# Ten unread matmuls go to the head of an AdaLN layer's attention stage, sixteen are added around its last output projections

## The chip, the cores and the metric

One Trainium2 chip, eight NeuronCores. Each core runs the same program on one of eight sequences (256 tokens by 256 features) with a full copy of the weights; no core waits for another. The metric is the device time of one execution in microseconds (us), taken on the slowest of the eight cores. One execution was also recorded by the hardware profiler. Below, PE is TensorE, DVE is VectorE, ACT is ScalarE, POOL is GpSimd and SP is SyncE.

## The reference, cut to what matters

```python
mod = (silu(c) @ wmod).reshape(8, 6, 1, 256)          # sa, ca, ga, sb, cb, gb
h = layernorm(x) * (1 + ca) + sa
x = x + ga * attention(h)                              # gated delta rule
h = layernorm(x) * (1 + cb) + sb
x = x + gb * experts(h)                                # 16 experts of width 176, top 4 per token, and a shared one

def attention(x):                                      # 16 key heads of 128, two value heads for each
    qkv = x @ W_qkv.T;  z = x @ W_z.T
    beta = sigmoid(x @ W_b.T)
    decay = exp(-softplus(x @ W_a.T + dt_bias) * exp(A_log))
    q, k, v = causal_conv4(qkv);  k = k / norm(k)
    for t in tokens:                                   # per head
        delta = (v_t - k_t @ S) * beta_t
        S = S * decay_t + outer(k_t, delta)
        o_t = q_t @ S
    return (rmsnorm(o) * norm_w * silu(z)) @ W_out.T
```

`ga` and `gb` are kept at least 0.25 away from zero. All arithmetic is float32 by the reference.

## The kernel before, in words

The kernel has two blocks, `attention_phase` and `experts_phase`. In each, every engine has its own list of instructions, written out by hand, and semaphores tie the lists together. At the end of a block all engines meet: each drains its own work, and none starts the next block before all have (line 119, the end of the block).

Attention handles the 16 key heads in eight units of two heads, and the 256 tokens in two chunks of 128. For each unit the PE projects k, q, v0, v1, z0 and z1 (`project`, lines 396 to 401; each float32 product is made of three matmuls of rounded halves), DVE and ACT convolve, keys are transposed and normalised (`turn`), the decays are spread to all partitions by a matmul (`spread_decay`, line 427) and scanned by DVE (`scan`, line 1518), and a triangular system of 128 tokens is inverted level by level (`start_inverse`, `level`, `update`), solved and read out. At the end of a unit its outputs are normalised by POOL (line 1389), transposed (`turn_outputs`, line 526), gated by DVE (`gate_outputs`, line 1607) and multiplied by W_out into the bank `yacc` (`project_outputs`, line 537). Up to four units are in flight at once; the order on the PE is fixed.

Ahead of unit 0 stand the first modulation (`modulate_first`, line 366: eight matmuls with one column for the shift, eight for the scale, each group after its DMA of `wmod`; the records of one float32 matmul can be several), the transposes of the normalised x (`turn_x`, line 375), the input projection for the decays (`project_decays`, line 383) and unit 0's k. The first chain runs on through the convolutions and the keys' norms to `normalise_keys` (line 1510), then `scan(0, 0)`, which also needs the diagonal from POOL (`decay_starts`, line 1349) and the decays spread by the PE. `spread_decay(0, 0)` waits for the split decays that ACT writes at line 1092.

`keep_busy(times, step, n)` (line 353) issues matmuls of 512 columns on a tile of fp16 zeros, into a bank that nobody reads before the next use overwrites it. The experts block has a function of the same name on other data (line 2165): nine of its matmuls stand ahead of its first transposes (line 2172), three behind them. `keep_busy` waits only where its bank is not free; the default bank, `res1_0` of unit 0, makes no wait.

Behind the last `project_outputs(7, 1, *)` the PE has nothing more in the block. DVE adds the gated attention output to x and takes statistics in two halves (lines 1995 to 1999), and with that the block ends.

Of the kernel before, what the change touches and what calls it, by code (L numbers as in the profile page):

```python
# [111 lines left out]
def attention_phase(nc, k, ins):  # L112
# [6 lines left out]
    with ExitStack() as ctx:  # L119
# [7 lines left out]
        def of(buffers, n):  # L127
            return buffers[n % len(buffers)]
# [69 lines left out]
        def bank(step):  # L198
            return ps[:, place[STEP[step][0]], :]
# [53 lines left out]
        def wait_emptied(eng, step, n):  # L253

            eng.wait_ge(emptied[STEP[step][0]], count(step, n) + 1)

        def wait_free(eng, step, n):

            if count(step, n):
                eng.wait_ge(emptied[STEP[step][0]], count(step, n))  # L260

        def fills(ins, step):
            ins.then_inc(filled[STEP[step][0]], 1)
# [88 lines left out]
        def _(pe):  # L352
            def keep_busy(times, step="res1_0", n=0):
                wait_free(pe, step, n)
                for _ in range(times):
                    pe.matmul(bank(step), zeros[:], zeros[:].unsqueeze(1).broadcast_to([P, 4, P]),
                              start=True, stop=True)

            def modulate_first(w):

                if w == 0:
                    pe.wait_ge(c_silu, 1)
                pe.wait_ge(wmod_in[w], 16)
                for f in range(KH):
                    for h in range(KH):
                        last = pe.matmul(ps_mod[w][:, f:f + 1], wmod[:, w, h, f * P:(f + 1) * P], k.scT[:, h:h + 1],
                                         start=(h == 0), stop=(h == KH - 1))
                last.then_inc(mod_ready, 1)
# [17 lines left out]
            def project(n, step, b):  # L386

                s, which = SPLIT[step]
                out = bank(step)[:, b * T:(b + 1) * T]
                if b == 0:  # L390
                    pe.wait_ge(low_done[s], 2 * n + which + 1)
                    wait_free(pe, step, n)
                if (n, step, b) == (0, "k", 0):
                    pe.wait_ge(hh_done, KH)
                for h in range(KH):
                    pe.matmul(out, Wh[s][:, b, h, :], k.hh[:, h, :], start=(h == 0), stop=False)  # L396
                    pe.matmul(out, Wl[s][:, b, h, :], k.hh[:, h, :], start=False, stop=False)  # L397
                if (n, step, b) == (0, "k", 0):
                    pe.wait_ge(hl_done, 1)
                for h in range(KH):  # L400
                    last = pe.matmul(out, Wh[s][:, b, h, :], k.hl[:, h, :], start=False, stop=(h == KH - 1))  # L401
                if b == PER_UNIT - 1:
                    fills(last, step)
# [117 lines left out]
            def turn_outputs(n, c):  # L521
                pe.wait_ge(o_normed[c], n + 1)
                step = f"Ot{c}"
                wait_free(pe, step, n)
                for q in range(4):
                    last = pe.transpose(bank(step)[:, q * P:(q + 1) * P], On[:, 4 * c + q, :], k.ident[:])
                fills(last, step)

            def project_outputs(n, c, b):

                wait_emptied(pe, f"Ot{c}", n)
                if n == 0:
                    pe.wait_ge(y_zeroed, 1)
                pe.wait_ge(of(wo_loaded, n), 16 * (n // 2 + 1))
                for v in range(VPH):
                    q = 2 * b + v
                    last = pe.matmul(yacc[:, c, :], gated[:, c, q * P:(q + 1) * P], of(WO, n)[:, b, v, :],  # L537
                                     start=False, stop=True, skip_group_check=True)
                if b == PER_UNIT - 1:
                    last.then_inc(projected[c], 1)  # L540
# [9 lines left out]
            def modulate(i, h):  # L550

                if (i, h) == (0, 0):
                    pe.wait_ge(k.wmod_rest_in, 16)
                    wait_free(pe, "k", UNITS)
                m = 6 + i
                last = pe.matmul(mod2[:, i:i + 1], k.wmod_rest[:, h, (m - 4) * P:(m - 3) * P],
                                 k.scT[:, h:h + 1], start=(h == 0), stop=(h == KH - 1))
                if (i, h) == (3, KH - 1):
                    last.then_inc(mod2_ready, 1)
# [10 lines left out]
                    last.then_inc(gates_ready, 1)  # L570

            pe.wait_ge(zeroed, 1)
            modulate_first(0)
            modulate_first(1)
            turn_x()
# [10 lines left out]
            keep_busy(7, "res1_0", 0)  # L586
            project(0, "z0", 0)
            project(0, "z0", 1)
            keep_busy(10)
            keep_busy(2, "res1_0", 0)  # L590
            spread_decay(0, 0)
            keep_busy(3, "res1_0", 0)
# [342 lines left out]
            project_outputs(6, 1, 1)  # L935
            project_outputs(7, 0, 0)
            project_outputs(7, 0, 1)
            turn_outputs(7, 1)
            modulate(2, 1)
            modulate(3, 0)  # L940
            modulate(3, 1)
            project_outputs(7, 1, 0)
            project_outputs(7, 1, 1)

        @block.scalar
        def _(act):
# [1455 lines left out]
def adaln_layer(nc, ins, out):  # L2402
    with ExitStack() as ctx:
        def sb(name, shape, dt=mybir.dt.float32):
# [47 lines left out]
        k.tail_loaded, k.wmod_rest_in, k.stored = (  # L2452
            ctx.enter_context(nc.semaphore(n)) for n in ("tail_loaded", "wmod_rest_in", "stored"))
        attention_phase(nc, k, ins)
        experts_phase(nc, k, ins, out)

# [86 lines left out]
```

## Time and profile before

| | us |
|---|---|
| timed runs: median of 3 (lowest, highest) | 387.77 (386.71, 388.09) |
| the profiled execution's own time | 389.31 |
| its span on the slowest core, core 6 | 387.5 |
| spans of all cores, 0 to 7 | 381.5, 383.4, 380.6, 380.9, 381.9, 380.6, 387.5, 384.5 |
| PE busy on core 6 | 359.4 (93% of the span) |
| DVE, ACT, POOL busy on core 6 | 296.0, 262.5, 211.7 |

The span runs from a core's first instruction to its last. A row of the timeline gives start, duration, engine, line, operation and tiles, and in brackets the idle time of the engine before it with what ended it. Matmul ends are modelled, so durations of consecutive matmuls overlap; the step from start to start is the price of one. The granted clock is a share of TensorE's full speed: 1.0 is 2.4 GHz, 0.5 is 1.2 GHz.

### The profile page before, as it was taken

What the parts mean: (1) busy time and instruction counts of PE and PEld (TensorE: products, weight loads), DVE (VectorE), ACT (ScalarE), POOL (GpSimd) and SP (SyncE); (2) the same over time, 40 slices, a digit from 0 to 9 for tenths busy, and PEclk for the clock granted to TensorE, in tenths of its full rate; (3) what the DMA queues carried; (4) which work ended last, traced back from release to release, by engine and by line L of the source; (5) the groups of instructions that cost most, each with busy time, mean ns of one, the idle gap of its engine ahead of it and who ended that gap; (6) DMA issues with size and microseconds to landing.
All of it is one profiled execution on the core that took longest, in us unless ns stands there. A gap on an engine that the chain in (4) does not pass through costs nothing. (4 is left out here: it accounts for less than half of the span.)

```text
span 387.5 us, 9223 instructions; the slowest of 8 cores (380.6 to 387.5 us)
## 1 busy us (share of the span) xinstructions
PE 359.4 (93%) x3406; PEld 318.2 (82%) x3406; DVE 296.0 (76%) x625; ACT 262.5 (68%) x702; POOL 211.7 (55%) x188
## 2 busy tenths in 40 slices
PE   3978799999999999999999999999999679999995
PEld 3546678899999989998999998998868449999895
DVE  3797989989988896997998889787343656566865
ACT  3652775888887887877878787877845043576563
POOL 1365568449445754773784474780122153689744
PEclk9999999999999999999999999999999766999999
DMA  7910140400310340060051028014510089300000
GB/s 184 316 65 3 33 135 0 130 38 3 112 56 2 89 132 3 2 220 2 3 160 61 2 66 230 13 27 147 156 55 2 0 200 313 139 2 3 0 3 27
DMA packets 8684, 30.33 MB, mean 78 GB/s; under 512 B 1920, under 2 KB 2656, under 8 KB 7488
## 3 DMA queue, kind: packets, MB, share of 16 engines
q1 hardware_dynamic: 8352, 29.22, 24.8%
q8 instruction: 28, 0.46, 0.5%
q10 hardware_dynamic: 288, 0.52, 0.4%
q14 instruction: 16, 0.13, 0.1%
HBM read 29.47 MB, written 0.26 MB: 77 GB/s over the span
## 5 line engine op out<-in xcount | busy, mean ns | idle before, releaser
L1362 POOL TENSOR_TENSOR Wl<-W,Wh 128x512 fp32r<-128x512 f32 x48 | 63.2, 1324 | 44.1 <-ACT Wh L959 34.1
L396 PE MATMUL ps<-hh,Wh 128*128 128x256 f32 x192 | 56.7, 317 | 3.3 <-DVE KQ L1497 1.0
L1370 POOL TENSOR_TENSOR U<-Araw,ident 128x512 f16<-128x512 f32 (+1 forms) x32 | 41.0, 1297 | 22.8 <-DVE Araw L1539 22.8
L1014 ACT ACTIVATE XZ<-ps 128x512 f16<-128x512 f32 x80 | 47.1, 601 | 9.3 <-PE ps L473 8.9
L397 PE MATMUL ps<-hh,Wl 128*128 128x256 f32 x192 | 50.2, 284 | 0.0
L1564 DVE TENSOR_TENSOR N<-ps,mlev 128x256 f16<-128x256 f32 x96 | 38.4, 417 | 7.0 <-PE ps L460 6.6
L396 PEld LDWEIGHTS ps<-hh,Wh 128*128 128x128 f32 x192 | 36.7, 191 | 6.8 <-issue 4.8
L1497 DVE SCALAR_TENSOR_TENSOR rawv<-ps,W,rawv 128x255 f32<-128x255 f32 (+2 forms) x96 | 41.6, 474 | 0.8
L401 PE MATMUL ps<-hl,Wh 128*128 128x256 f32 x192 | 38.6, 283 | 0.0
L1022 ACT ACTIVATE Y<-ps 128x512 f32<-128x512 f32 x48 | 28.8, 600 | 13.8 <-PE ps L491 12.5
L397 PEld LDWEIGHTS ps<-hh,Wl 128*128 128x128 f32 x192 | 36.9, 192 | 0.2
L537 PE MATMUL ps<-WO,gated 128*128 128x256 f32 x128 | 35.7, 406 | 0.9 <-DVE gated L1607 0.9
L1384 POOL TENSOR_TENSOR oscale<-omean,half 128x4 f32<-128x4 f32 x16 | 16.9, 1056 | 35.5 <-ACT omean L1054 35.4
L446 PE MATMUL ps<-Y,U 128*128 128x128 f32 x256 | 35.3, 281 | 0.2
L446 PEld LDWEIGHTS ps<-Y,U 128*128 128x128 f32 x256 | 31.5, 192 | 1.0 <-issue 0.6
L959 ACT ACTIVATE Wh<-W 128x512 fp32r<-128x512 f32 x45 | 28.0, 633 | 4.7 <-PE ps L401 4.7
L401 PEld LDWEIGHTS ps<-hl,Wh 128*128 128x128 f32 x192 | 29.9, 192 | 0.0
L2128 PE MATMUL ps_ffn<-hh,Fh 128*128 128x256 f32 x96 | 27.0, 301 | 0.6 <-ACT hh L2241 0.6
L1518 DVE TENSOR_TENSOR_SCAN E<-ps,diagb 128x512 f32<-128x512 f32 x16 | 19.5, 1220 | 10.2 <-PE ps L427 10.2
L2129 PE MATMUL ps_ffn<-hh,Fl 128*128 128x256 f32 x96 | 25.9, 290 | 0.0
L537 PEld LDWEIGHTS ps<-WO,gated 128*128 128x128 f32 x128 | 22.8, 196 | 3.4 <-DVE gated L1607 1.4
L473 PE MATMUL ps<-XZ,N 128*128 128x64 f16 x384 | 25.4, 193 | 0.0
(219 smaller groups left out, 1024.6 us busy)
## 6 DMA issues: line engine op xcount, KB each, us to landing
W<-in_wh SPq DMA_DIRECT2D x7, 1552.0 KB, 9.3
F_rest<-in_fw SPq DMA_DIRECT2D x16, 384.0 KB, 11.4
WO<-in_wo SPq DMA_DIRECT2D x8, 512.0 KB, 4.0
W<-in_fw SPq DMA_DIRECT2D x8, 384.0 KB, 6.3
W<-in_wh SPq DMA_DIRECT2D x1, 1280.0 KB, 9.7
late<-in_wmod_rest SPq DMA_DIRECT2D x1, 1024.0 KB, 5.7
esel<-in_esel SPq DMA_DIRECT2D x1, 528.0 KB, 10.6
On<-in_wmod SPq DMA_DIRECT2D x2, 256.0 KB, 5.0
```

The lines of the kernel that those rows point to most:

```text
L396: pe.matmul(out, Wh[s][:, b, h, :], k.hh[:, h, :], start=(h == 0), stop=False)
L397: pe.matmul(out, Wl[s][:, b, h, :], k.hh[:, h, :], start=False, stop=False)
L401: last = pe.matmul(out, Wh[s][:, b, h, :], k.hl[:, h, :], start=False, stop=(h == KH - 1))
L446: last = pe.matmul(bank(step)[:, q * P:(q + 1) * P], left(q), right(q), start=True, stop=True)
L537: last = pe.matmul(yacc[:, c, :], gated[:, c, q * P:(q + 1) * P], of(WO, n)[:, b, v, :], start=False, stop=True, skip_group_check=True)
L959: act.activation(Wh[s][:], projection_weights(n, step), ACT.Copy).then_inc(high_done[s], 1)
L1014: ins = act.activation(both, bank(step).rearrange("p (w j b) -> p w j b", w=2, b=b), ACT.Copy)
L1022: empties(act.activation(Y[:, 4 * c:4 * c + 4, :].rearrange("p q n -> p (q n)"), bank(step), ACT.Copy), step)
L1362: pool.tensor_tensor(Wl[s][:], projection_weights(n, step), Wh[s][:].bitcast(fp32), ALU.subtract) \
L1370: pool.tensor_tensor(out[:, 4 * c:4 * c + 4, :], Araw[:, c].rearrange("p b v t -> p (b v) t"), k.ident[:].unsqueeze(1).broadcast_to([P, 4, ...
L1497: last = dve.scalar_tensor_tensor(out[:, b, back:T], src[:, b, 0:T - back], tap(n, step, back, b), out[:, b, back:T], ALU.mult, ALU.add)
L1564: empties(dve.tensor_tensor(half(N[b][:], b, g, 0), columns(bank(step)[:, 0:256], b), mask, ALU.mult), step)
```

## The change

A block of ten unread matmuls leaves its place ahead of unit 0's `spread_decay(0, 0)` and is put in front of `modulate_first(0)`, behind the wait for the zeroed tile. Sixteen more are added: one between `project_outputs(7, 0, 1)` and `turn_outputs(7, 1)`, three ahead of `project_outputs(7, 1, 0)`, twelve behind `project_outputs(7, 1, 1)`, as the last PE work of the block. No other engine's list changes, and no DMA.

```diff
             pe.wait_ge(zeroed, 1)
+            keep_busy(10)
             modulate_first(0)
             modulate_first(1)
             turn_x()
@@
             keep_busy(7, "res1_0", 0)
             project(0, "z0", 0)
             project(0, "z0", 1)
-            keep_busy(10)
             keep_busy(2, "res1_0", 0)
             spread_decay(0, 0)
             keep_busy(3, "res1_0", 0)
@@
             project_outputs(7, 0, 0)
             project_outputs(7, 0, 1)
+            keep_busy(1, "Ot1", 7)
             turn_outputs(7, 1)
             modulate(2, 1)
             modulate(3, 0)
             modulate(3, 1)
+            keep_busy(3)
             project_outputs(7, 1, 0)
             project_outputs(7, 1, 1)
+            keep_busy(12)
```

## Rows read from the trace of the kernel before

**Rows 1.** Spans and mean granted clock of three of the eight cores.

```profile
core 0: 381.5 us, clock 1.000
core 6: 387.5 us, clock 0.977
core 7: 384.5 us, clock 0.990
```

**Rows 2.** Page: granted clock in 40 slices of core 6's span.

```profile
PEclk9999999999999999999999999999999766999999
```

**Rows 3.** Windows of core 6: width, busy us (x count) by engine, clock, DMA.

```profile
100.00:200.00 100.00, 99.58 (x1105) 93.39 (x1104) 86.43 (x184) 81.09 (x225) 60.26 (x52) 1.00 0.21 66
...
305.00:310.00 5.00, 2.73 (x7) 1.63 (x6) 2.03 (x5) 0.00 (x0) 0.00 (x0) 0.51 0.00 0
310.00:320.00 10.00, 7.68 (x28) 4.44 (x29) 4.87 (x11) 4.60 (x7) 5.70 (x5) 0.67 0.81 203
320.00:340.00 20.00, 20.00 (x132) 19.02 (x132) 12.18 (x30) 9.85 (x22) 10.05 (x8) 0.86 0.64 215
```

**Rows 4.** The same windows' view for core 0.

```profile
310.00:340.00 30.00, 28.01 (x203) 24.83 (x201) 20.20 (x44) 18.61 (x41) 21.33 (x17) 1.00 0.69 211
```

**Rows 5.** Timeline of core 6's PE from the last transposes to the first experts.

```profile
302.37 0.66 PE L526 MATMUL ps<-ident,On 128*128 128x128 f32 x4 [0.26 <-POOL On L1389]
...
304.50 3.23 PE L537 MATMUL ps<-WO,gated 128*128 128x256 f32 x8 [0.91 <-DVE gated L1607]
310.79 4.00 PE L2165 MATMUL ps_ffn<-N,ident 128*128 128x512 f16 x9 [3.06 <-PEq L119]
314.58 0.98 PE L2172 MATMUL ps_ffn<-ident,ln_xn 128*128 128x128 f32 x4
...
316.80 0.38 PE L2128 MATMUL ps_ffn<-hh,Fh 128*128 128x256 f32 x1 [0.59 <-ACT hh L2241]
...
318.47 0.57 PE L2134 MATMUL ps_ffn<-hl,Fh 128*128 128x256 f32 x2 [0.94 <-DVE hl L2338]
```

**Rows 6.** Timeline of core 0, the same stretch, with DVE's last row of the block.

```profile
304.07 1.99 PE L537 MATMUL ps<-WO,gated 128*128 128x256 f32 x8 [0.91 <-DVE gated L1607]
...
308.36 0.43 DVE L1999 BATCH_NORM_STATS2 ln_stats<-x 128x6 f32<-128x256 f32 x1
...
309.12 2.10 PE L2165 MATMUL ps_ffn<-N,ident 128*128 128x512 f16 x9 [3.06 <-PEq L119]
311.17 0.66 PE L2172 MATMUL ps_ffn<-ident,ln_xn 128*128 128x128 f32 x4
```

**Rows 7.** Timeline of core 6 around unit 0's decays.

```profile
27.03 0.41 ACT L1092 ACTIVATE dsplit<-gated 32x256 bf16<-32x256 f32 x1
...
27.25 2.76 PE L356 MATMUL ps<-zeros 128*128 128x512 f16 x12
...
27.79 2.05 POOL L1349 TENSOR_TENSOR diagb<-ident,tokw 128x512 f32<-128x512 f32 x2 [1.93 <-DVE tokw L1676]
...
28.43 0.67 DVE L1510 TENSOR_TENSOR Ktok<-ps,kscale 128x512 f32<-128x512 f32 x1
...
30.74 1.22 DVE L1518 TENSOR_TENSOR_SCAN E<-ps,diagb 128x512 f32<-128x512 f32 x1 [1.64 <-PE ps L427]
```

**Rows 8.** Timeline of core 0: its first scan.

```profile
30.31 1.22 DVE L1518 TENSOR_TENSOR_SCAN E<-ps,diagb 128x512 f32<-128x512 f32 x1 [1.62 <-PE ps L427]
```

**Rows 9.** Timeline of core 6's head.

```profile
0.82 0.11 DVE L1701 MEMSET zeros<- 128x64 uint32 x1 [0.82 <-PEq L2534]
...
5.63 1.84 PE L366 MATMUL ps<-scT,On 128*128 128x1 f32 x8 [5.63 <-DMA On<-in_wmod]
...
7.83 1.87 PE L366 MATMUL ps<-scT,On 128*128 128x1 f32 x8 [0.36 <-DMA On<-in_wmod]
...
10.44 1.49 PE L356 MATMUL ps<-zeros 128*128 128x512 f16 x3
...
16.75 1.15 ACT L1062 ACTIVATE Wh<-W 128x512 fp32r<-128x512 f32 x2
```

**Rows 10.** Timeline of core 5's first modulation.

```profile
4.60 3.85 PE L366 MATMUL ps<-scT,On 128*128 128x1 f32 x16 [4.60 <-DMA On<-in_wmod]
```

**Rows 11.** DMA issues by line: KB each, median us from issue to landing.

```profile
W<-in_wh SPq DMA_DIRECT2D x1, 1280.0 KB, 9.7
```

## The prediction

> **What bounds the kernel now.** I read the spans of the cores first. All cores do the same work, yet core 6 takes 387.5 us, core 7 384.5 and core 0 381.5, and the mean granted clock falls in the same order: 0.977, 0.990, 1.000 [rows 1]. So the metric is set by whichever core loses most clock. The page says where: on core 6 the clock is full in every slice but a few around four fifths of the span [rows 2]. The windows narrow it down. In 100 to 200 us the PE is busy 99.58 of 100 us at clock 1.00, so the middle is bound by the PE, whose order is fixed. From 305 the clock is 0.51, 0.67 and 0.86 in three stretches [rows 3], while core 0 has 1.00 [rows 4].
>
> Then I laid the timelines of cores 6 and 0 side by side from the last output projections on. From the first of them to the end core 6 takes 387.5 - 304.50 = 83.0 us, core 0 381.5 - 304.07 = 77.4: 5.6 us for the same instructions [rows 1, 5, 6]. It comes in three pieces:
> - the eight records of line 537 take 3.23 instead of 1.99: 1.2;
> - from the first of the nine unread matmuls at line 2165 to the transposes at line 2172 it is 314.58 - 310.79 = 3.8 instead of 311.17 - 309.12 = 2.05: 1.7;
> - from those transposes to the end it is 72.9 instead of 70.3: 2.6.
>
> Ahead of the fall the PE had short work and gaps: 0.26 us until POOL's On, 0.91 us until DVE's gated. Behind the projections come 3.06 us of idle at the meeting of the engines [rows 5], on core 0 as well [rows 6], but there the clock stayed.
>
> Last I read the start, because a gain there is carried through. First scan to end is 381.5 - 30.31 = 351.2 us on core 0 [rows 1, 8]; on core 6 it is 387.5 - 30.74 = 356.8 [rows 1, 7], which is the same once the 5.6 are taken off. Between the first scan and the tail nothing differs between the cores, so what moves that scan moves the end.
>
> **The change, part by part.**
>
> *Ten unread matmuls leave unit 0's decays.* Today twelve run in 2.76 us ahead of `spread_decay(0, 0)` [rows 7]. One costs about 0.216 (twelve starts and a tail), so ten are 2.2 us. The PE starts them at 27.25. The split decays are ready at 27.03 + 0.41 = 27.44, POOL's first half of the diagonal at about 27.79 + 1.03 = 28.8, the normalised keys at 28.43 + 0.67 = 29.10. The scan starts at 30.74, after 1.64 us in which DVE waits for the PE alone. Without the ten the decays are spread by about 28.1, and the scan starts at 29.10, right behind the keys, which are late next. `turn(0, "Kback")` also waits for these keys and then follows at once, and the second scan follows as now. Gain: 1.64 us on the path, 1.62 on core 0. Bounds: 0 if something outside the chain holds the next steps, and at most the 2.2 of the matmuls. I see no outside holder, since the first scan is where the cores differ and 351.2 us later they end, so I take 1.64. The ten also kept the PE occupied; five more unread matmuls, the spread, the transposes and the gram products stay in that stretch. The price if the clock falls there is bounded by what a fall late in the tail cost, 2.6.
>
> *Ten unread matmuls ahead of the first modulation.* The zeroed tile is ready at 0.82 + 0.11 = 0.93; the first modulation starts at 5.63, when its DMA lands [rows 9]. Three unread matmuls of this form take 1.49 us at 10.44, where nine take 2.10 later on [rows 6, 9], so at this point the PE runs at its lower level. A step is (4.00 - 2.10)/9 = 0.21 longer there, about 0.43 [rows 5, 6]; ten take 4.3 and end at 5.2 to 5.3. On core 6 this fits ahead of 5.63 and costs nothing. On core 5 the DMA lands at 4.60 and all sixteen records are bound by the PE [rows 10]: up to 0.7 us late there. But that core ends at 380.6 and is not the slowest, so the metric doesn't see it. If the PE starts the ten a microsecond late, core 6 loses up to 0.7. The other way, if the ten raise the clock early and it is still up at 7.83, the second group's 1.87 us halves: 0.9 gained. If it stays up until the first keys are projected, more comes, down to the next limit: the rest of unit 0's weights, issued near 4.5, lands 9.7 us later at 14.2, and ACT uses it at 16.75 [rows 9, 11], so 2.5 us at the most. Between +0.7 and -2.5 I take 0. On core 6 the modulation begins when its DMA lands, before and after, and between and behind the two groups there is little that would keep the clock up. Both ends stay in the range.
>
> For these first microseconds the profile's granted clock reads full. The Trainium skill ("TensorE: Matmul & The Clock Gate", Part 1 on the HAM clock gate) says the opposite, that the throttled state is the default and activity releases it. By the clock row alone the ten would end at 3.1 and could do nothing; by the rule they end at 5.3 and can raise the clock. The step lengths above side with the rule.
>
> *One unread matmul ahead of the last transposes.* 0.22 us in a gap of 0.26 that POOL's On ends [rows 5]; hidden by POOL. Its bank wait is one that `turn_outputs(7, 1)` has to make anyway. Without the cover it costs 0.22.
>
> *Three ahead of the last projections.* 0.65 us in the gap of 0.91 that DVE's gated ends; hidden by DVE. At the lower level they are 1.3 and cost 0.4. Nothing is late behind them.
>
> *Twelve behind the last projections.* They delay no reader: DVE starts when the projections signal. But the PE now reaches the meeting later. On core 0 the projections end at 304.07 + 1.99 = 306.06, twelve take 2.6 and end near 308.7; DVE is through at 308.36 + 0.43 = 308.79, and the next block starts at 309.12 [rows 6]. So 0.1 us of cover is left and the cost is 0. At the lower level twelve take 5.1, and the meeting moves by 5.1 - 2.7 = 2.4.
>
> *What they do to the clock.* With them the PE has no gap over about 0.3 us from the last transposes to the meeting and 0.5 at it, where it had 0.26, 0.91 and 3.06. That unread zeros hold the clock is shown at unit 0: from 27.25 on the PE had almost only those for five microseconds [rows 7], and the clock stayed full [rows 2]. I take all 5.6 us of core 6. Bounds: 0, if the fall has another cause; 5.6, all there is. The last 2.6 are the least sure. Core 6 recovered and fell again only after the gaps of 0.59 and 0.94 in the experts block [rows 5], which the change doesn't touch. Core 0 passed the same place without a fall, so I count this piece as a consequence, and the other reading as a rival.
>
> **The sum.** Span of the slowest core: 387.5 - 1.64 - 5.6 = 380.3. The profiled execution's own time is 1.8 longer than its span (389.31 - 387.5), so 382.1. The timed median, 387.77, is 1.5 below the profiled run: those executions lost less clock. As the loss is what goes away, both come down to the same level. Forecast 382.1, 1.5% faster.
>
> **The rivals.**
> - *The clock still falls in the experts block on some core.* The gaps of 0.59 and 0.94 remain and core 6 fell after them. Against: core 0 did not. Price 2.6 on a slow-starting core: 384.7; about 383.5 if an early core is hit.
> - *The head gives something too.* The clock comes up during the ten and stays. For: the PE gets four microseconds of steady work there. Against: idle until 5.63 and one-column matmuls follow. 382.1 - 0.9 = 381.2, at the utmost 379.6.
> - *The tail's falls are not prevented*, because they come from something else than the gaps. Then only the scan's 1.64 is left: 387.77 - 1.64 = 386.1.
> - *Slower: unread zeros do not hold the clock.* Then the clock falls at unit 0's decays, 2.6, the tail falls as before, and the added ones run at the lower level: the three cost 0.4, the twelve push the meeting by 2.4. 387.77 - 1.64 + 2.6 + 0.4 + 2.4 = 391.5. It decides from the point where the clock is already low at the last projections. Against it stands the full clock over unit 0's unread matmuls.
>
> **How the numbers follow.** Forecast 0.52 (own range 381 to 383.5), clock falls in the experts block 0.22, head gains 0.12, tail not held 0.10, slower 0.04. A change of this kernel can be told from none at about 0.5%, 1.9 us. The first three are faster: 0.86; the fourth is within 0.5%: 0.10; the last is slower: 0.04. The range goes from 380.0, part of the head's gain, to 385.8, above a fall in the experts block and short of an unheld tail.
>
> **What would show it.** (1) The first scan starts 1.6 us earlier on every core, its idle time before it near zero. (2) Granted clock 1.00 on all cores from 300 to 310 us; the eight records of line 537 in 1.99, the nine of line 2165 in 2.10. (3) The idle before line 2165 near 0.5 us, and DVE's last row still ahead of it by 0.33. (4) First scan to end 351.2 on most cores. (5) The first modulation on core 6 still ended by its DMA. The prediction is wrong if a core shows a low clock at line 537, if the scan moves and its lead is gone by the tail, or if the idle before line 2165 is gone and the block starts late.

## The result, and the profile after

The changed kernel takes 382.24 us (median of five), the kernel before 387.77: ratio 0.9865, 95% interval 0.9847 to 0.9883. The forecast was 382.1, in a range of 380.0 to 385.8. Two of the five executions, 421 and 423 us, had a whole die on a lower clock; the comparisons below, and the medians of the other kernels, leave such executions out, and the median of the three that remain here is 381.86.

The profiled execution took 381.77 us with a span of 380.0. These are its cores (span, mean granted clock):

```profile
core 0: 380.0 us, clock 0.988
core 2: 377.7 us, clock 0.994
core 6: 379.9 us, clock 0.999
core 7: 379.9 us, clock 0.991
```

Before, the slowest core stood 6 us above core 0 [rows 1]; now seven of eight lie within 1.3 us of each other and none stands out. The clock column alone would mislead. It reads full until the clock first rises: before, core 0 had 1.000 although its three unread matmuls at 10.38 us took 1.49, the time of the lower level. Now the clock rises and falls within the head, and the column counts that fall. The 0.988 does not mean that core 0 lost more than before.

The PE of core 0 from the last transposes to the first experts (start, duration, line, operation, count, idle before), and DVE's last row of the block, as in [rows 6]:

```profile
299.96 0.38 PE L356 MATMUL ps<-zeros 128*128 128x512 f16 x1
300.38 0.66 PE L526 MATMUL ps<-ident,On 128*128 128x128 f32 x4
300.88 0.73 PE L556 MATMUL ps<-scT,late 128*128 128x1 f32 x6
301.47 0.81 PE L356 MATMUL ps<-zeros 128*128 128x512 f16 x3
302.52 1.99 PE L537 MATMUL ps<-WO,gated 128*128 128x256 f32 x8 [0.24 <-DVE gated L1610]
304.35 2.75 PE L356 MATMUL ps<-zeros 128*128 128x512 f16 x12
...
306.81 0.43 DVE L2002 BATCH_NORM_STATS2 ln_stats<-x 128x6 f32<-128x256 f32 x1
...
307.57 2.10 PE L2168 MATMUL ps_ffn<-N,ident 128*128 128x512 f16 x9 [0.47 <-PEq L119]
309.62 0.66 PE L2175 MATMUL ps_ffn<-ident,ln_xn 128*128 128x128 f32 x4
```

Four things matter here. The idle of 0.26 is gone, that of 0.91 is 0.24, that of 3.06 is 0.47. The eight records of line 537 take 1.99 us. From DVE's last row (306.81 + 0.43 = 307.24) to the next block it is 0.33 us as before, so the twelve did not delay the meeting. From the last projections to the end it is 380.0 - 302.52 = 77.5 us, where core 6 had 83.0 and core 0 77.4 [rows 1, 5, 6].

The same core's granted clock there (width, busy us of PE, PEld, DVE, ACT, POOL with counts, clock, DMA):

```profile
300.00:305.00 5.00, 4.72 (x27) 3.11 (x26) 2.88 (x7) 0.00 (x0) 0.33 (x1) 1.00 0.00 0
305.00:310.00 5.00, 4.53 (x23) 1.98 (x21) 3.25 (x11) 2.19 (x4) 1.06 (x2) 1.00 0.22 53
310.00:320.00 10.00, 8.86 (x59) 7.28 (x58) 7.30 (x18) 5.96 (x10) 7.81 (x6) 1.00 0.97 275
```

Unit 0's decays on core 0, as in [rows 7]:

```profile
26.64 0.42 ACT L1095 ACTIVATE dsplit<-gated 32x256 bf16<-32x256 f32 x1
...
27.40 2.05 POOL L1352 TENSOR_TENSOR diagb<-ident,tokw 128x512 f32<-128x512 f32 x2 [1.94 <-DVE tokw L1679]
...
27.82 0.38 PE L427 MATMUL ps<-dsplit,dsel 96*128 96x256 bf16 x2 [0.36 <-ACT silz L999]
...
28.04 0.67 DVE L1513 TENSOR_TENSOR Ktok<-ps,kscale 128x512 f32<-128x512 f32 x1
...
28.72 1.22 DVE L1521 TENSOR_TENSOR_SCAN E<-ps,diagb 128x512 f32<-128x512 f32 x1
```

The scan has no bracket any more: it starts right behind the keys (28.04 + 0.67). Its wait of 1.64 us for the PE is gone. First scan to end is 380.0 - 28.72 = 351.3 us, as it was on core 0 [rows 1, 8].

The head of cores 0 and 6, as in [rows 9]; first core 0's PE:

```profile
0.99 4.45 PE L356 MATMUL ps<-zeros 128*128 128x512 f16 x10 [0.99 <-DVE zeros L1704]
5.23 1.27 PE L366 MATMUL ps<-scT,On 128*128 128x1 f32 x8
7.16 1.05 PE L366 MATMUL ps<-scT,On 128*128 128x1 f32 x8 [0.65 <-DMA On<-in_wmod]
8.07 0.64 PE L375 MATMUL ps<-ident,DQS 128*128 128x128 f32 x4
...
10.78 1.94 PE L383 MATMUL ps<-hT,wab 128*64 128x256 f32 x4 [1.42 <-DVE hT L1634]
```

its clock in four windows:

```profile
0.00:5.00 5.00, 4.01 (x10) 1.34 (x10) 2.40 (x12) 2.62 (x3) 0.20 (x4) 1.00 0.48 133
5.00:10.00 5.00, 3.70 (x25) 2.92 (x23) 1.58 (x7) 1.27 (x4) 0.95 (x2) 0.93 0.96 254
10.00:15.00 5.00, 4.22 (x15) 3.10 (x16) 4.46 (x9) 2.29 (x6) 1.02 (x1) 0.50 1.00 305
15.00:20.00 5.00, 4.50 (x24) 2.68 (x23) 3.64 (x7) 4.35 (x9) 2.95 (x2) 0.89 0.93 333
```

then core 6's PE:

```profile
0.99 4.45 PE L356 MATMUL ps<-zeros 128*128 128x512 f16 x10 [0.99 <-DVE zeros L1704]
...
5.24 1.71 PE L366 MATMUL ps<-scT,On 128*128 128x1 f32 x8
...
7.67 1.86 PE L366 MATMUL ps<-scT,On 128*128 128x1 f32 x8 [0.73 <-DMA On<-in_wmod]
```

On both the ten start at 0.99 and take 4.45, 0.43 a step. On core 0 they raised the clock: the second modulation group takes 1.05 instead of 1.87, the transposes 0.64. Then it fell again; the clock is 0.50 from 10 to 15 us, and line 383 takes 1.94. On core 6 nothing changed: 1.71 and 1.86 are the lower level's times. Both cores reach the first scan at nearly the same time, 28.7 and 28.6. What core 0 won it gave back: its key matmuls of line 397 still take 0.41 at 13.0 to 15.4 us, where before they took 0.28 from 14.0 on. Not every core gave it all back. On core 2 the clock was up again for the keys (0.28 from 11.65), and its first scan is at 26.42, where it was at 29.34 with a wait of 1.62. But that core does not set the time.

### The profile page after: what moved, and what is told of

Its sections match the earlier page's. It is cut to its first block and busy times, and to the rows that moved or that the text cites. A ratio compares the mean times of both kernels' runs of the same rounds, so it can differ in the third digit from the quotient of the medians.

```text
span 380.0 us, 9255 instructions; the slowest of 8 cores (377.7 to 380.0 us)
## 1 busy us (share of the span) xinstructions
PE 358.0 (94%) x3422; PEld 314.2 (83%) x3422; DVE 295.9 (78%) x625; ACT 262.3 (69%) x702; POOL 212.9 (56%) x188
## 5 line engine op out<-in xcount | busy, mean ns | idle before, releaser
L537 PE MATMUL ps<-WO,gated 128*128 128x256 f32 x128 | 34.5, 394 | 0.2 <-DVE gated L1610 0.2
L2131 PE MATMUL ps_ffn<-hh,Fh 128*128 128x256 f32 x96 | 25.9, 291 | 0.6 <-ACT hh L2244 0.6
L2132 PE MATMUL ps_ffn<-hh,Fl 128*128 128x256 f32 x96 | 25.0, 282 | 0.0
L460 PE MATMUL ps<-XZ,U 128*128 128x64 f16 x384 | 24.2, 193 | 0.9 <-ACT XZ L1017 0.8
```

What stands on the lines that cost most here:

```text
L2131: pe.matmul(up_bank(s, w), high[:, cols], hh[:, h, :], start=(h == 0), stop=False)
L2132: pe.matmul(up_bank(s, w), low[:, cols], hh[:, h, :], start=False, stop=False)
```

## The experiments

My theory: the gain has two parts that add, 1.64 us of the scan's wait and the rest from the clock at the block's end; the ten at the head are worth nothing on the core that sets the time. Rivals: the head carries a part of it; only one of the tail's three places matters; the twelve are not free; unread matmuls of zeros do not hold the clock.

**The tail alone.**

```diff
             pe.wait_ge(zeroed, 1)
-            keep_busy(10)
             modulate_first(0)
...
             project(0, "z0", 1)
+            keep_busy(10)
             keep_busy(2, "res1_0", 0)
```

> The sixteen around the last output projections are added; the ten stay at unit 0's decays and nothing stands ahead of the first modulation. Theory (the change's gain is the clock at the tail plus the scan's wait, and they add): the first scan still waits 1.64 us for the PE, the clock is full from the last projections on, every core takes 351.2 us from first scan to end, so about 383.8 us where the kernel with the whole change took 382.2. Rival (the ten ahead of the modulation also change when the tail meets the clock, or carry part of the gain): slower than 384.5 with falls of the clock at line 537 on some cores.

Measured: 383.97 us, ratio 0.9917 (0.9902 to 0.9932). Its first scan still waits 1.62 to 1.64 us for the PE on every core. Its slowest core, core 1, has the tail's times of the changed kernel:

```profile
304.47 1.99 PE L537 MATMUL ps<-WO,gated 128*128 128x256 f32 x8 [0.25 <-DVE gated L1610]
306.31 2.75 PE L356 MATMUL ps<-zeros 128*128 128x512 f16 x12
309.52 2.10 PE L2168 MATMUL ps_ffn<-N,ident 128*128 128x512 f16 x9 [0.47 <-PEq L119]
```

So the sixteen alone bring 3.1 us against the 387.07 of the kernel before on this chip, and the missing move costs 2.0 to 2.1 against the changed kernel's 381.86 and, run again below, 381.98. From the last projections to the end it is 77.4 to 77.6 us on all eight cores.

**The move alone.**

```diff
-            keep_busy(1, "Ot1", 7)
             turn_outputs(7, 1)
...
-            keep_busy(3)
             project_outputs(7, 1, 0)
             project_outputs(7, 1, 1)
-            keep_busy(12)
```

> Only the ten are moved to the head; nothing is added at the tail. Theory: the scan starts right behind the keys (1.6 us earlier), but the clock falls again at the last projections or behind them on some cores; about 386.1 us, and at least two cores with more than 355 us from first scan to end. Rival (the head's ten or the shifted start alone took the tail's falls away): no core falls, 382 to 382.5.

Measured: 384.57 us, ratio 0.9940 (0.9920 to 0.9961). The profiled execution, 386.96, lies above the median. Its core 5 repeats core 6's tail of before [rows 5] nearly to the hundredth:

```profile
302.10 3.23 PE L537 MATMUL ps<-WO,gated 128*128 128x256 f32 x8 [0.91 <-DVE gated L1607]
308.39 4.00 PE L2165 MATMUL ps_ffn<-N,ident 128*128 128x512 f16 x9 [3.06 <-PEq L119]
312.18 0.98 PE L2172 MATMUL ps_ffn<-ident,ln_xn 128*128 128x128 f32 x4
...
316.09 0.59 PE L2134 MATMUL ps_ffn<-hl,Fh 128*128 128x256 f32 x2 [0.96 <-DVE hl L2338]
```

and its window from 305 to 310:

```profile
305.00:310.00 5.00, 1.94 (x5) 0.58 (x5) 3.22 (x11) 1.64 (x4) 0.69 (x1) 0.50 0.00 0
```

The earlier start did not take the fall away, so the rival is out; all eight cores lost clock around the tail in this execution. From the last projections to the end core 5 takes 83.0 us, cores 1 and 4 81.0, the other five 78.7, where 77.5 is the time without a fall. The median saves 2.5 us, where the scan's wait gives 1.64. That is no contradiction: the interval of the ratio reaches from 1.5 to 3.1 us saved. Whether the move also changes how much clock a slow core loses at the tail is left open.

**Without the ten at the head.**

```diff
             pe.wait_ge(zeroed, 1)
-            keep_busy(10)
             modulate_first(0)
```

> The whole change without the ten ahead of the first modulation: they are dropped altogether. Theory (the head's ten give nothing on the slowest core, whose modulation is ended by its DMA): 382.2, within 0.2. Rival A (the early rise of the clock is worth something): 382.8 to 383.2. Rival B (the ten do harm on the slowest cores, where the clock is raised early, falls again, and rises later than it did before): 381.5.

Measured: 382.47 us (all four executions 382.26 to 382.59), ratio 0.9877 (0.9861 to 0.9894); the changed kernel has 0.9865 and, run again below, 0.9868. It is 0.5 to 0.6 us above 381.86 and 381.98, and the intervals of the ratios overlap. So the head's ten give about half a microsecond or nothing; the theory's 0.2 is missed by a little, rival A's lower end of 0.6 is not excluded, and rival B, a faster kernel, did not come. The slowest core's first scan is at 29.38 us here, at 28.72 in the changed kernel and at 28.98 in its repetition.

This kernel and the tail alone ran on one chip and differ only by the ten at unit 0's decays: 383.97 - 382.47 = 1.5 us. That is the cleanest measure of what their leaving is worth, against 1.64 in the sum.

**The twelve only.**

```diff
-            keep_busy(1, "Ot1", 7)
             turn_outputs(7, 1)
...
-            keep_busy(3)
             project_outputs(7, 1, 0)
             project_outputs(7, 1, 1)
             keep_busy(12)
```

> Of the sixteen at the tail only the twelve behind the last projections stay; the one and the three are left out. Theory: the gaps of 0.26 and 0.91 us ahead of the last projections are what ended in the fall at line 537 on three cores of the kernel before, and are open again: some core shows a low clock in 302 to 306 us, its twelve run partly at the lower level and push the meeting; 383 to 386 us. Rival (the long idle behind the projections is the only one that matters): 382.2, no fall.

Measured: 382.87 us, ratio 0.9885 (0.9867 to 0.9903). Cores 5 and 7, the slowest, lost the clock at line 537; this is core 5:

```profile
301.96 3.51 PE L537 MATMUL ps<-WO,gated 128*128 128x256 f32 x8 [0.91 <-DVE gated L1608]
305.26 2.96 PE L356 MATMUL ps<-zeros 128*128 128x512 f16 x12
308.53 2.10 PE L2166 MATMUL ps_ffn<-N,ident 128*128 128x512 f16 x9 [0.30 <-PEq L119]
```

The gap of 0.91 is open again and the projections take 3.51 instead of 1.99, the theory's fall. But behind the twelve the clock is up: the nine of line 2166 take 2.10, not 4.00. That the twelve brought it back is not shown. On core 7 of the kernel before, which fell at line 537 too, it also came back, with the PE idle, and was lost again behind the meeting:

```profile
308.40:311.70 3.30, 0.87 (x5) 0.43 (x6) 2.41 (x8) 0.90 (x2) 0.34 (x1) 1.00 0.00 0
311.80:315.00 3.20, 3.20 (x12) 1.63 (x10) 0.92 (x3) 1.76 (x4) 2.35 (x3) 0.50 1.00 272
```

What the twelve did is that no second fall follows. From the last projections to the end the two fallen cores take 78.9 and 79.0 us here, where fallen cores before took 80.0 and 83.0 and a core without a fall 77.5. So the twelve save all but the 1.5 of the projections, and the one and the three save that. The theory and its rival were each half right. As a time the 0.9 to 1.0 us over the changed kernel lies within the overlap of the intervals, and just short of the 383 of the expectation.

**Twenty-four instead of twelve.**

```diff
             project_outputs(7, 1, 1)
-            keep_busy(12)
+            keep_busy(24)
```

> The changed kernel with twenty-four instead of twelve behind the last projections. Theory (twelve end 0.1 us before DVE would let the blocks meet; each further one costs its full 0.216): the meeting is 12 x 0.216 - 0.1 = 2.5 us later, 384.7. Rival (the meeting does not wait for unread matmuls that are still in the array): 382.2.

Measured: 384.53 us, ratio 0.9936 (0.9912 to 0.9961), against a forecast of 384.7. DVE's last row and the next PE work on core 4:

```profile
304.63 5.34 PE L356 MATMUL ps<-zeros 128*128 128x512 f16 x24
...
307.09 0.43 DVE L2002 BATCH_NORM_STATS2 ln_stats<-x 128x6 f32<-128x256 f32 x1
...
310.27 2.10 PE L2168 MATMUL ps_ffn<-N,ident 128*128 128x512 f16 x9 [0.30 <-PEq L119]
```

DVE ends at 307.09 + 0.43 = 307.52, the block starts at 310.27: 2.75 us later, 0.33 of it the usual. The PE ends at 304.63 + 5.34 = 309.97, 2.45 us behind DVE. So unread work at the end of a block is waited for like any other, and the meeting is late by what exceeds DVE's tail.

**Without the other nine at unit 0's decays.**

```diff
-            keep_busy(2, "res1_0", 0)
             spread_decay(0, 0)
-            keep_busy(3, "res1_0", 0)
             turn(0, "Kback")
-            keep_busy(2, "res1_0", 0)
             spread_decay(0, 1)
             gram(0, 0)
-            keep_busy(1, "res1_0", 0)
             gram(0, 1)
-            keep_busy(1, "Xt1", 0)
             project(0, "v0", 0)
```

> The changed kernel without the other nine unread matmuls between unit 0's z0 and v0 projections (2, 3, 2, 1 and 1). Theory (unread zeros hold the clock, and the ones that were left are what holds it now that the ten are gone): on two or more cores the clock falls between 28 and 36 us and unit 0's chain loses 1 to 2 us there: 383 to 384.5. Rival (the real work around is enough): no fall; the scan is bound by the keys and starts at the same time: 382.2.

Measured: 384.32 us, ratio 0.9923 (0.9894 to 0.9952), 2.3 to 2.5 us over the changed kernel. Core 5, 382.5 us, then core 4, 378.4 us, in windows from 28 to 44:

```profile
28.00:36.00 8.00, 6.78 (x34) 5.30 (x35) 6.69 (x9) 1.80 (x4) 4.99 (x5) 0.79 0.01 3
36.00:44.00 8.00, 5.53 (x55) 5.14 (x53) 6.92 (x13) 4.14 (x9) 6.17 (x5) 0.79 0.00 1
```

```profile
28.00:36.00 8.00, 5.49 (x34) 4.42 (x34) 7.28 (x11) 3.46 (x7) 5.44 (x5) 1.00 0.00 0
36.00:44.00 8.00, 6.96 (x92) 6.30 (x93) 7.34 (x20) 5.39 (x12) 4.45 (x4) 1.00 0.16 36
```

Four cores fell in this stretch, each twice, and four did not. On those that fell the way from the first scan to the last transposes is 2.8 to 3.1 us longer than the changed kernel's 300.38 - 28.72 = 271.7. The scan itself starts behind the keys as in the changed kernel. The matmuls of zeros hold the clock: the ten could go because these nine stay. The price on a core is above the 1 to 2 us of the expectation; each of these cores paid for two falls.

**A head without gaps.**

```diff
-            keep_busy(10)
+            keep_busy(12)
             modulate_first(0)
+            keep_busy(4)
             modulate_first(1)
```

> The changed kernel with twelve instead of ten ahead of the first modulation and four more between its two groups. In the changed kernel six of eight cores showed full clock from 4 to 6 us on, lost it again at 8 to 9, behind the one-column matmuls, and took until 11 to 16 us to get it back. Theory (what was gained at the head was given back by that fall): with the gaps filled the clock stays full on most cores from about 5 us on, unit 0's first key matmul starts near 11.5 instead of 12.4 to 13.6, and the first scan near 27.4 on the slowest core: 381.0 us. Rival (the head is bound by DMA and DVE there, the clock matters little): 382.2; on a core that stays at the lower level the added ones cost up to 1.3 and the slowest core is worse: 383.5.

Measured: 381.85 us (four executions, 380.16 to 382.70), ratio 0.9862 (0.9828 to 0.9895). Seven of eight cores held the clock from its rise until the keys; on core 0:

```profile
7.69 1.05 PE L366 MATMUL ps<-scT,On 128*128 128x1 f32 x8 [0.57 <-DMA On<-in_wmod]
...
10.58 1.05 PE L383 MATMUL ps<-hT,wab 128*64 128x256 f32 x4 [0.69 <-DVE hT L1635]
...
11.56 0.38 PE L396 MATMUL ps<-hh,Wh 128*128 128x256 f32 x1
```

Line 383 takes 1.05 instead of 1.94, and the first keys begin at 11.56 instead of 12.65. The first scan is at 26.1 to 26.7 us on seven cores and at 27.97 on core 2, which lost the clock at 10.8 (0.66 in its window from 10 to 15) and with 379.2 us sets the time. The mechanism is shown. As a time it is no gain over the changed kernel's 381.86, and the 381.0 of the theory was missed: a single core that falls takes it back. In the best execution, 380.16, no core stood out, and in the two of 382.7 one core was 1.9 to 2.5 us behind the next.

**DVE's clearing behind the first scan.**

```diff
                 dve.tensor_copy(...).then_inc(tokw_ready, 1)
-                dve.wait_ge(tokw_ready, 1)
-                dve.memset(yacc, 0.0).then_inc(y_zeroed, 1)
...
             scan(0, 0)
+            dve.wait_ge(tokw_ready, 1)
+            dve.memset(yacc, 0.0).then_inc(y_zeroed, 1)
             scan(0, 1)
```

> The changed kernel with DVE's clearing of the output bank (0.48 us and a wait of 0.18 ahead of unit 0's key normalisation) moved behind the first scan, where DVE waits 0.63 us for the PE. Theory (with the ten gone the first scan waits for DVE's own list alone): the scan starts up to 0.3 us earlier, when POOL's diagonal comes, everything behind it as well: 381.9 to 382.0. Rival (the PE's spread of the decays is late next): no change, 382.2.

Measured: 381.99 us, ratio 0.9874 (0.9853 to 0.9894). As a time it cannot be told from the changed kernel. The scan of core 3, the slowest, shows what is late next:

```profile
28.89 1.22 DVE L1521 TENSOR_TENSOR_SCAN E<-ps,diagb 128x512 f32<-128x512 f32 x1 [0.42 <-POOL diagb L1352]
```

The keys are ready 0.42 us ahead, and POOL's diagonal ends the wait, on this core and on the seven others, as the theory said.

**The changed kernel again, and both edits together.**

> The changed kernel once more, as the mark for the next two on the same chip: 382.2, within 0.4.

Measured: 381.98 us (381.71 to 382.00), ratio 0.9868 (0.9838 to 0.9898).

The next kernel has the two edits above together, the last has fourteen and five instead of twelve and four.

> Twelve unread matmuls ahead of the first modulation, four between its groups, and the clearing of the output bank moved behind the first scan. Theory (both gains are ahead of the first scan and add: about 0.4 from the head, 0.2 from DVE's list): 381.6. Rival (a single core whose clock still falls in the head sets the time): as the changed kernel, 382.1.

Measured: 381.08 us (six executions, 379.75 to 381.57), ratio 0.9844 (0.9817 to 0.9871).

> The same with fourteen and five. Theory (with twelve and four one core of eight still lost the clock at 10.8 us; more cover the stretch on every core): no core falls in the first 15 us, and the time is steadier and lower, 380.5 to 381. Rival (the added ones delay the slow cores as much as the clock gives them): 381.6 to 382.

Measured: 381.17 us (380.23 to 382.30), ratio 0.9846 (0.9817 to 0.9875). In its profiled execution two cores still lost the clock near 11 us, so more unread matmuls do not make it steadier; that theory falls. Both versions come out 0.8 to 0.9 us below the changed kernel on the same chip; each is 0.2% better by its median, with overlapping intervals. Of all the versions run, the one with twelve, four and the late clearing has the lowest median.

## Why the prediction was right, point by point

- *What bounds it.* That the core with the most lost clock at the tail sets the metric held: with the tail's gaps closed, the way from the last projections to the end is 77.5 us on the slowest core, 5.5 less.
- *The ten leaving the decays, 1.64.* The wait is gone and the keys are late next, as worked out. As a time it is 1.5 us, from the two kernels that differ by nothing else. Nothing outside the chain held the next steps: first scan to end is 351.2 to 351.4 on every core.
- *The clock at the decays.* It stayed full on every core of the changed kernel. The bound for a fall was 2.6; with the other nine gone too a core lost 2.8 to 3.1, so the bound was a little short.
- *The ten at the head, 0.* The size was nearly right, 0 to 0.6 us; its reason was not. I expected the clock to come up hardly or not at all behind them. It came up on six of eight cores, and core 0 began its keys a microsecond earlier (12.65, before 13.69). What cancelled it was the fall that followed, and that on core 0 the clock then came back later than before. I had this rise among the rivals at 381.2 and did not see that it is followed by a loss. That so little was left on the cores that set the time was luck: core 2 kept its gain.
- *Point (5) of what would show it failed.* Core 6's first modulation group began at 5.24 right behind the ten, not by its DMA. The second group did wait for its DMA (0.73), so nothing was late behind it. The point as stated missed for the first group, without a cost.
- *The one and the three, hidden.* Held: the transposes follow without idle, and 0.24 of the 0.91 is left. They prevent the fall at line 537, 1.5 us on a core that would have it.
- *The twelve, 0.1 us of cover.* Held: 0.33 from DVE's last row to the next block, and twelve more cost 2.4 us.
- *The last 2.6 as a consequence.* Held in every profiled execution with the tail filled: ten kernels with eight cores each, the changed one and all runs but the move alone and the twelve only, show no fall from the last projections until the PE's work is over, though the gaps of 0.59 and 0.94 remain. The clock falls on every core in the last microseconds, behind the PE's last matmul (376.0 us on core 0), where it costs nothing. In the move alone the core with core 6's tail had that second fall again.
- *The rival with the tail not held* was put at 386.1; that kernel takes 384.6. It counts from 387.77, and on that chip the kernel before takes 387.07: less 1.64 it is 385.4, inside the interval. The clock loss that a median execution has at the tail measures 2.6 to 2.7 us over the changed kernel, not 4.0, with that interval around it.

The Trainium skill ("TensorE: Matmul & The Clock Gate", Part 1 on the HAM clock gate) says that the throttled state is the default and activity releases it. The trace agrees: ten unread matmuls from 0.99 on have steps of 0.43 us though the clock row reads 1.00, and behind them the second modulation group takes 1.05 instead of 1.87. On cores 3 and 6 the same ten did not raise the clock.

## What to carry to other kernels

Where cores do the same work, set the slowest one's timeline beside the fastest one's: what differs is not the program, and here it was 5.6 us of clock at the seam of two blocks. Unread matmuls are free only under a wait that something else ends: count them against it in microseconds, and where they stand ahead of a matmul that the critical chain waits for, they cost what no other wait covers, at unit 0's decays 1.64 of their 2.2 us. A clock raised early is worth something only if it is held until the work that it should speed up has come.

## What the runs showed of the hardware

- A clock lost once can be lost again soon: at unit 0's bare decays all four cores that fell, fell again some ten microseconds later, and so did three of the four that fell at the tail before the change (cores 1, 6 and 7). In the move alone only one of eight did, with the twelve only none of two. The price was 1.2 us (one fall behind the projections), 1.5 (line 537 alone), 2.8 to 3.1 (two falls at the decays), and up to 5.6 (the tail).
- With one and the same program, some cores fall at a gap and others don't: in the profiled executions four of eight at the bare decays, two of eight with the twelve only. The slowest of eight cores then sees what a median core doesn't.
- Matmuls whose results nobody reads still hold up the end of a block, here by 2.4 us for twelve.
